# Four weight buffers within the heads, and the first output-projection steps moved later

## The edit

Within the heads the raw chunks go round four buffers instead of two: the two `w_raw`, and two of the four that held the V chunks (for Q/K chunks) or two new ones over `xT_lo`, behind `late` (for output chunks). The loads of the Q/K chunks and of the first two output chunks are issued two chunks further ahead; those of the output chunks after them stay in the slots where they were. The first use of the two new buffers waits until the projection's last use of `xT_lo`. The first two steps of the output projection move from behind slots 23 and 25 to behind slots 25 and 26.

```diff
+RAWS_AHEAD = 4
 def raw_home(n):
-    return RAW_RING + (n - V_CHUNK) % V_RAWS if V_CHUNK <= n < V_CHUNK + KT else n % RAW_RING
+    if n < V_CHUNK:
+        return n
+    if n < V_CHUNK + KT:
+        return RAW_RING + (n - V_CHUNK) % V_RAWS
+    if n < WO_CHUNK:
+        return (0, 1, RAW_RING + 1, RAW_RING + 3)[(n - V_CHUNK - KT) % RAWS_AHEAD]
+    return (0, 1, RAW_RING + V_RAWS, RAW_RING + V_RAWS + 1)[(n - WO_CHUNK) % RAWS_AHEAD]
...
-        late = nc.alloc_sbuf_tensor_at("late", [P, OWN * D], F32, offset=late_base)
+        late = nc.alloc_sbuf_tensor_at("late", [P, (OWN + 2) * D], F32, offset=late_base)
...
-        raws = [w[:, :] for w in w_raw] + [early[:, i] for i in range(V_RAWS)]
+        raws = ([w[:, :] for w in w_raw] + [early[:, i] for i in range(V_RAWS)]
+                + [late[:, (OWN + i) * D:(OWN + i + 1) * D] for i in range(2)])
...
-        w_loaded = [sem(f"w_loaded{i}") for i in range(RAW_RING + V_RAWS)]
+        w_loaded = [sem(f"w_loaded{i}") for i in range(RAW_RING + V_RAWS + 2)]
...
                 if raw_uses(n):
                     wait_low(sp, max(i for i in range(n) if raw_home(i) == raw_home(n)))
+                elif n >= WO_CHUNK:
+                    sp.wait_ge(w_used, WO_CHUNK)
                 sp.dma_start(raw_chunk(n), w_chunks[n]).then_inc(w_loaded[raw_home(n)], 16)
...
             for n in range(V_CHUNK + V_RAWS + 1, V_CHUNK + 2 * V_RAWS):
                 load_w(n)
+            load_w(QK_CHUNK + 4)
             load_words(3)
-            load_w(QK_CHUNK + 4)
+            load_w(QK_CHUNK + 5)
+            for n in range(SLOT_CHUNK, SLOT_CHUNK + 2):
+                load_w(n)
             load_words(4)
-            for n in range(QK_CHUNK + 5, SLOT_CHUNK + 1):
-                load_w(n)
             stack(1)
             for s in range(HEADS):
-                n = SLOT_CHUNK + 1 + s // 2
-                if s % 2 == 0:
+                n = SLOT_CHUNK + 2 + s // 2
+                if s % 2 == 0 and n < WO_CHUNK + 2:
                     load_w(n)
+                if s % 2 == 0 and WO_CHUNK + 3 <= n < F_CHUNK + 1:
+                    load_w(n - 1)
...
-            early = {HEADS - 9: [(0, 0)], HEADS - 7: [(1, 0)], HEADS - 5: [(2, 0)], HEADS - 3: [(3, 0)],
+            early = {HEADS - 7: [(0, 0)], HEADS - 6: [(1, 0)], HEADS - 5: [(2, 0)], HEADS - 3: [(3, 0)],
                      HEADS - 1: [(4, 0)], HEADS: [(0, 1)], HEADS + 1: [(5, 0), (1, 1)],
                      HEADS + 3: [(2, 1), (6, 0)], HEADS + 4: [(3, 1)]}
```

## What the kernel has to compute

```python
def reference(x, Wq, bq, Wk, bk, Wv, bv, Wo, bo, qweight, lut4, lut8, bias):   # x: (4, 512, 1024)
    x = x + attention(layernorm(x))     # 32 heads of 32, causal; q, k, v = x @ W.T + b; out @ Wo.T + bo
    x = x + ffn(layernorm(x))           # a linear layer whose weight is looked up from bit planes
    return x

def ffn(x):
    mask = norm(x, axis=-1) > 64.0
    w_l = dequant_kbit(qweight, lut4, 4)    # lut[o, code]: the code is put together from 4 (or 8) bit planes
    w_h = dequant_kbit(qweight, lut8, 8)
    return where(mask[..., None], x @ w_h.T, x @ w_l.T) + bias
```

## Baseline

| | before |
|---|---|
| median of 3 runs (lowest, highest) | 317.45 us (315.42, 317.74) |
| profiled execution: its time, span of its slowest core | 316.28 us, 314.5 us |
| busy PE, DVE, ACT, POOL | 84%, 74%, 50%, 47% |
| mean granted TensorE clock of the slowest core (core 4) | 0.961 |
| mean DMA rate | 107 GB/s |

### Its profile

How to read it: one execution, slowest core, us unless ns; L and a number is a source line. 1 busy time by engine, 2 the same in 40 slices (tenths; PEclk the granted TensorE clock), 3 DMA queues, 4 the chain that set the end, 5 groups by cost and what they waited for, 6 DMA issues and landing times.

```text
span 314.5 us, 4434 instructions; the slowest of 8 cores (308.1 to 314.5 us)
## 1 busy us (share of the span) xinstructions
PE 264.6 (84%) x1593; PEld 210.8 (67%) x1593; DVE 231.7 (74%) x300; ACT 158.8 (50%) x215; POOL 146.5 (47%) x170
## 2 busy tenths in 40 slices
PE   0488999999988999986998999875849779998992
PEld 0377888886876777864886778654627656776781
DVE  1568688979399968894699798954795669587631
ACT  1324741632954577823955778363732863273500
POOL 5455552672556557364094574550565462033200
PEclk9999999999999999999799999996996898999999
DMA  8896473001255156055054370641633028000712
GB/s 167 197 277 220 115 164 129 10 0 67 78 141 142 69 123 171 0 128 158 15 134 146 88 205 4 143 140 40 179 133 134 4 72 195 2 0 0 135 68 73
DMA packets 16826, 33.55 MB, mean 107 GB/s; under 512 B 7808, under 2 KB 7808, under 8 KB 16800
## 3 DMA queue, kind: packets, MB, share of 16 engines
q1 hardware_dynamic: 16064, 31.02, 35.7%
q0 software_dynamic: 736, 2.20, 4.1%
HBM read 22.72 MB, written 1.05 MB: 76 GB/s over the span
## 4 chain that ended last, share of the span: by engine, by line
PE 34%; DVE 24%; POOL 11%; issue 10%; ACT 8%; DMA 6%; SPq 5%; DVEq 0%; ACTq 0%; POOLq 0%
PE k_ps L1116 7%; DVE look L843 6%; PE score_ps L1252 5%; SPq L441 5%; DVE ffn_w L843 4%; PE q_ps L1116 3%; DMA w_raw<-w_chunks 3%; PE q_ps L1252 3%; PE k_ps L1252 3%; DMA ffn_w<-x 3%; PE pv_ps L1165 2%; DVE masks L856 2%; POOL spare L542 2%; DVE w_lo L397 2%; PE st_ps L1148 2%
## 5 line engine op out<-in xcount | busy, mean ns | idle before, releaser
L555 POOL TENSOR_SCALAR max_cols<-row_max 128x2 fp32r<-128x2 f32 x32 | 27.6, 862 | 75.8 <-DVE row_max L829 75.6
L542 POOL TENSOR_SCALAR look<-masks,lut_diff,lut 128x1024 f32<-128x1024 uint16 x23 | 41.7, 1815 | 29.2 <-DVE masks L865 21.9
L843 DVE COPY_PREDICATED ffn_w<-masks,look 128x1024 int32<-128x1024 uint16 x24 | 39.9, 1662 | 0.6
L843 DVE COPY_PREDICATED look<-masks,look 128x1024 int32<-128x1024 uint16 x24 | 33.0, 1375 | 4.6 <-POOL look L542 4.6
L650 ACT ACTIVATE w_hi<-w_raw 128x1024 fp32r<-128x1024 f32 x20 | 21.2, 1061 | 26.7 <-DMA w_raw<-w_chunks 22.4
L676 ACT ACTIVATE look<-masks,lut,lut_diff 128x1024 f32<-128x1024 uint16 x22 | 27.3, 1239 | 9.0 <-DVE ffn_w L843 8.8
L752 ACT ACTIVATE probs<-st_ps 128x768 f32<-128x768 f32 x32 | 25.9, 809 | 10.6 <-PE st_ps L1151 10.2
L1116 PE MATMUL k_ps<-xT_hi,w_hi 128*128 128x512 f32 (+1 forms) x72 | 28.4, 394 | 1.4 <-POOL w_lo L397 1.4
L722 ACT ACTIVATE stack<-tr_ps 4x256 fp32r<-4x256 f32 x32 | 12.1, 377 | 30.6 <-PE tr_ps L1178 30.4
L828 DVE TENSOR_REDUCE row_max<-score_ps 128x1 f32<-128x256 f32 x32 | 13.4, 418 | 18.9 <-PE score_ps L1137 18.9
L1116 PE MATMUL k_ps<-xT_hi,w_lo 128*128 128x512 f32 (+1 forms) x72 | 26.6, 370 | 0.0
(11 more groups left out here) (266 smaller groups left out, 714.0 us busy)
## 6 DMA issues: line engine op xcount, KB each, us to landing
w_raw<-w_chunks SPq DMA_DIRECT2D x24, 512.0 KB, 4.3
stack<-qk_parts SPq DMA_DIRECT2D x96, 96.0 KB, 2.2
early<-w_chunks SPq DMA_DIRECT2D x8, 512.0 KB, 5.5
ffn_w<-x SPq DMA_DIRECT2D x4, 512.0 KB, 4.0
late<-x SPq DMA_DIRECT2D x2, 512.0 KB, 4.2
late<-bo POOLq DMA_DIRECT2D x2, 512.0 KB, 5.7
late<-fbias POOLq DMA_DIRECT2D x2, 512.0 KB, 6.2
out<-values SPq DMA_DIRECT2D x4, 256.0 KB, 2.4
```

The lines of the kernel that those rows point to most:

```text
L542: pool.tensor_scalar(look_buffer(o, LEAF_TO[j]).bitcast(F32), low_bit[:, :], lut_diff[:, o, j:j + 1], lut[:, o, 2 * j:2 * j + 1], ALU.mult ...
L555: pool.tensor_scalar(hi, row_max[par][:, :], -1.0, None, ALU.mult).then_inc(neg_max_hi, 1)
L843: dve.copy_predicated(dst, masks[plane][:, :], src).then_inc(dq_done, 1)
```

## Timing with the edit

Change in run time: -2.8%.

The changed kernel takes 307.13 us (median of 4 runs, 306.68 to 308.6) where the kernel before takes 316.65 us (4 runs, one more than in the table before). The medians lie 9.5 us apart; by the ratio of the runs, 0.9719 with a 95% interval of 0.9683 to 0.9755, the gain is 2.8%, or 8.9 us (7.8 to 10.0).

A forecast was written before the change was run, and what follows sets the result against it. TensorE was taken to bound the heads while the Q/K projection fills their gaps. Terms of 3.2, about 1, 3.1 and 1.5 made 8.8 us; less 1.3, 7.5 us of 317.45 us: 310.0 us, range 304 to 316.

The forecast's parts named there:

- 4.2 us for the loads: Loads of raw chunks in the heads: 3.2 us for TensorE's first gap and about 1 us for the second.
- 3.3 us for the steps: First output step, moved two heads later: 3.1 us of wait and 1.5 us of clock, less 1.3 us taken back.
- late chunks held ScalarE and then TensorE: Stretch from 134 us: a late chunk held ScalarE 3.28 us, head copies came late, TensorE then idled 3.23 us.
- four buffers and loads further ahead cure it: Between 100 and 270 us: ScalarE's five DMA waits, 11.2 us, should go with loads two chunks further ahead.
- the first output step waited for its weight chunk: Right behind the last projection: 3.09 us of idle TensorE waiting for a weight chunk that is ready two heads later.
- The price of the crowded slots: Heads just after the projection: no filler, and three output steps in three heads in a row; 1.3 us taken back.
- Half of the clock's loss: 214 to 238 us: 1.5 us back, of roughly 3 us by which a clock of 0.80 stretches 15.64 us of work.
- The way to a slower end: Empty heads: TensorE waits on VectorE, packed steps delay scores 2 to 3 us each; about 321 us; over 1% slower 0.07.

## Review

### Why the prediction came out near, and what in it was wrong

The change gained 2.8%, 8.9 us by the ratio (9.5 us between the medians, 316.65 and 307.13 us); 310.0 us was forecast for a kernel of 317.45 us, a gain of 7.5 us, with 304 to 316 us as the range. The main cause of the measured gain is order: in two queues work that could have run stood behind work that couldn't, or that was less urgent. On SyncE's queue, raw chunks were issued behind twelve DMAs of a stack, the group of DMAs that lays out four heads; changing the loads alone gained 3.1 us. On TensorE, the first step of the output projection was due before VectorE had emptied the bank that it writes to, and held up the heads behind it; moving the steps alone gained 4.0 us (interval 0.1 to 7.9), and on top of the loads 5.8 us. That the total came near is in part luck: the forecast had the wrong cause for the wait of the first output step, and moving the steps helped all the same; and its 4.2 us for the loads, more than they measured alone, made up for some of what its 3.3 us for the steps lacked.

- **That late chunks held ScalarE and then TensorE: right.** The forecast read 3.28 us of ScalarE's wait for a chunk and 3.23 us of TensorE's idle time behind it, and put the loads at 4.2 us in all. In the profiled cores heads 9 to 23 fell from 76.67 to 71.83 us in the changed kernel; the loads alone gained 3.1 us (2.3 to 3.8) in the kernel's time. The forecast read its sum from the core on which the chunks were latest: over the eight cores this part gained 0.7 to 5.7 us. Two further waits of ScalarE, of 1.99 and 1.05 us at 168.85 and 187.83 us, cost nothing that lasted: TensorE was full there (44.43 of 46.00 us), and one head later the lead over the kernel before was 3.7 us again, as it had been one head earlier.
- **That four buffers and loads further ahead cure it: they do, but the buffers aren't what it takes.** The forecast named two things that held a load back, its place behind the stack and the low split two chunks earlier that frees its buffer, and didn't tell them apart. The low split had freed the buffer at 131.95 us, 9.7 us before the load was issued. With two buffers, and four loads merely put ahead of the stacks, the kernel took 313.2 us beside 312.8 us with the loads of the change alone. With the later steps as well it took 307.7 us beside 308.1 us for the changed kernel. The Trainium skill, "Perfetto Trace Analysis", section "Optimization Strategy", says that gaps which repeat on the engine that should be full can mean too few buffers. Here the gaps came at every fourth head and were not of that kind. The Trainium skill, "Perfetto Trace Analysis", section 'What "DMA-bound" means', counts as a limit of its own an issuing sequencer whose track is filled with DMA issues. For the length of a stack the trace agrees: 9.01 us of issues, one behind another.
- **That the first output step waited for its weight chunk: wrong, and this is the step that failed.** The forecast put TensorE's 3.09 us of idle time down to the chunk of weights that the step uses. That chunk had been ready for 12 us. The step waited for its bank `k_ps`, which VectorE emptied at 216.34 us, behind a lookup and another chunk's low split; the step began 0.11 us later. With only that VectorE order changed the wait fell from 3.09 to 0.99 us. Moving the step two heads later helps for a reason other than the one given: by then the bank is free.
- **The size of that term was too small.** It was put at 3.1 us of wait and 1.5 us of clock, less 1.3 us for crowded slots: 3.3 us. Between heads 23 and 24 the changed kernel gained 5.3 us in the profiled cores and 4.5 to 5.3 us from core to core. In the kernel's time the later steps brought 5.8 us on top of the loads; alone they brought 4.0 us, with an interval that doesn't exclude 3.3 us. What the sum left out is the step itself. Its six matmuls, from 216.45 to 219.14 us at the lower clock, stood ahead of the next scores and of the turning of the row maxima, so that wait and step, 5.8 us, lay in the path of the heads. With the wait cut to 1.0 us and the step left in its place, heads 23 to 24 still took 5.4 to 7.3 us, against 4.1 to 4.9 us in the changed kernel.
- **The price of the crowded slots isn't shown.** The forecast charged 1.3 us for three output steps in three heads in a row. In the profiled cores heads 24 to 31 take 36.12 us instead of 35.46 us, 0.7 us more. But with the loads alone, which crowd no slot, they take 36.05 us, with the later steps alone 33.93 us, and over the eight cores of the changed kernel 33.5 to 36.1 us. A difference of 0.7 us can't be put down to the crowding.
- **Half of the clock's loss was to come back, and less did.** In the profiled cores the mean granted clock of the stretch after the projection went from 0.80 to 0.84. By the forecast's own measure that is 0.20 of 15.64 us before and 0.16 of 15.51 us after: 0.6 us came back, not 1.5 us. It differed by core: before, the clock fell at the first output step on all eight cores, after on four of the eight, the slowest among them.
- **The way to a slower end did not happen.** The forecast feared that heads without projection work to fill their gaps would keep TensorE waiting for VectorE. TensorE did not wait longer than before: it was busy for 15.51 of 21 us, against 15.64 of 24 us.

What is left open: after the change ScalarE waits 4.46 us for an output chunk, again issued behind a stack, and the chain of waits passes through it. The wait came with the later steps, whatever the number of buffers: it is 4.0 us with the steps alone and 4.7 us with two buffers, loads ahead of the stack and later steps, but 0.4 us with the loads alone. No run shows whether taking it away would shorten the kernel.

### What to carry to other kernels

When an engine waits for a DMA, compare when the buffer came free with when the load was issued. If the load was issued late, look at what stands ahead of it in its queue before spending memory on buffers: here moving four loads ahead of the stacks (a gain of 3.2 us) was worth what four buffers with earlier loads were (3.1 us). When an in-order engine waits with no releaser named, list every semaphore in front of the instruction and find the one that came last. Work that can wait should not stand ahead of work on the path, and it costs its own length as well as its wait.

### What the runs showed of the hardware

TensorE's clock fell without a long wait. In the kernel before, it fell behind 3.09 us of idle TensorE, at the first output step. With that wait gone it still fell at this step. These are the stretch of the step before the change, and then, after it, the stretch ahead of the step and that of the step itself (its length, busy time and instructions of PE, PEld, DVE, ACT and POOL, then the granted clock, the DMA share and GB/s):

```profile
216.40:222.40 6.00, 5.95 (x28) 4.10 (x28) 2.14 (x3) 1.78 (x3) 1.03 (x1) 0.57 0.49 112
```

```profile
212.00:216.30 4.30, 2.87 (x23) 2.35 (x23) 4.22 (x5) 2.82 (x6) 3.62 (x4) 1.00 0.58 136
216.30:219.30 3.00, 3.00 (x11) 2.21 (x9) 2.97 (x7) 2.05 (x2) 2.92 (x4) 0.51 0.68 162
```

Ahead of the fall TensorE was busy for 2.87 of 4.30 us, and no idle time between its instructions there was over 1 us; the clock then stood at 0.51, its lower level of 1.2 GHz, for 3 us. In the same execution, four other cores ran the same step at the full clock: from the second on its matmuls stood 0.23 to 0.24 us apart, where they stand 0.42 to 0.43 us apart at the lower level. So did the slowest core of the kernel with two buffers, four loads ahead of the stacks and the later steps, with TensorE busy for 2.86 of the 4.30 us ahead of the step. What makes the clock fall on one core and not on another these rows don't show.

VectorE can take six times as long beside GpSimd as without it. After the change, the same operation of VectorE, with GpSimd's subtraction of a low split beside it, and then without one:

```profile
138.10 2.38 POOL L405 TENSOR_TENSOR w_lo<-w_raw,w_hi 128x1024 fp32r<-128x1024 f32 x1
138.13 2.64 DVE L879 TENSOR_SCALAR masks<-masks 128x1024 uint16<-128x1024 uint16 x1
...
228.43 0.42 DVE L879 TENSOR_SCALAR masks<-masks 128x1024 uint16<-128x1024 uint16 x1
```

It took 2.64 us beside the subtraction, which it outlasted by 0.29 us, and 0.42 us without it. The subtraction took 2.4 us here as elsewhere. The Trainium skill, "GPSIMD Engine Reference", section "Specifications", lists GpSimd's interfaces to SBUF as shared with VectorE, with contention for some forms of VectorE's instructions. These rows agree with the sharing; of which form the instruction is they don't show.

Twelve issues of a stack fill SyncE's queue for 7.35 to 9.23 us, some 0.6 us and more for each DMA of 96 KB, while a raw chunk of 512 KB lands in a median of 4.3 us: the issues, not the bytes, made the chunks late. The Trainium skill, "DMA: Bandwidth & Descriptors", section "Issuing engines are not separate DMA queues", calls the issuing time usually small beside the DMA itself. For one DMA of a stack that is so here, some 0.6 us beside a median of 2.2 us from issue to landing; but twelve in a row took about twice as long as the load behind them.
